# Reciprocal deviation ahead of the last bounding, and the largest hidden value taken from the sums in PSUM

### Which function is being tuned?

```python
# x: (2, 512, 128), ctx: (2, 154, 96), all float32
def bitnet_linear(x, W, b):                      # ternary weights, int8 activations
    w_scale = jnp.maximum(jnp.mean(jnp.abs(W)), 1e-05)
    qW = jnp.sign(W) * (jnp.abs(W) > 0.5 * w_scale)
    i_scale = jnp.maximum(jnp.max(jnp.abs(x)), 1e-08) / 127.0   # largest of the WHOLE input
    qx = jnp.clip(jnp.round(x / i_scale), -128.0, 127.0)
    return jnp.einsum('...i,oi->...o', qx, qW) * (w_scale * i_scale) + b

x = x + cross_attention_16_heads(layernorm(x), ctx)             # stage 1
x = x + silu_gated_ffn(layernorm(x))                            # stage 2, layernorm "2"
# stage 3, layernorm "3": BitNet cross attention
fused = bitnet_linear(layernorm(x), W_txt, b_txt)
for Wa, ba in ((W_att0, b_att0), (W_att1, b_att1)):
    kv = bitnet_linear(image_embeds, Wa, ba); k = concat([kv, kv])
    attn = softmax(fused @ k.T / sqrt(128))
    fused = fused + 0.1 * attn @ k
h = relu(bitnet_linear(concat([fused, mean of image_embeds]), W_f1, b_f1))   # 512 wide
x = x + bitnet_linear(h, W_f2, b_f2)             # needs the largest value of h first
# stage 4, layernorm "4": attention with q, k, v, o mixed from 16 experts per token
x = x + routed_attention(layernorm(x))
```

### What does the change do?

`ln_batch(2, 0)` moves ahead of the whole last group's bounding, and VectorE computes its statistics before it converts the FFN weights instead of after. In stage 3 GpSimd takes eight low parts, waits for the first level's scaled probabilities, takes the other eight, and waits for those of the second level before it starts on OEl. All four OEh copies of ScalarE move to the end of the first level. The eight sums of f1 get a PSUM bank each; VectorE reduces two banks at a time straight from PSUM, and gets the largest of h from the largest sums by one multiply and add with the bias (`hmx`), then a reduction over the eight columns. ScalarE computes `f1b` and takes each pair of banks after VectorE has reduced it. Three short holds are added in stage 1 and those of f1 are moved.

```diff
-        max_bank = [7, 6, 6, 2, 6, 6]
+        max_bank = [7, 6, 6, 2, 6, 2]
...
-                if v == NU * (NI - 1) + 2:
+                if v == NU * (NI - 1) - 1:
                     ln_batch(2, 0)
...
-            for e in range(6, E):
+            for e in range(6, 8):
+                weight_low(e)
+            pool.wait_ge(S("p1n"), B)
+            for e in range(8, E):
                 weight_low(e)
             for e in range(0, E, 4):
+                if e == 0:
+                    pool.wait_ge(S("p1n"), 2 * B)
                 pool.wait_ge(S("o_hi"), e // 4 + 1)
...
-            out_high(0)
-            out_high(1)
+                if l == 0:
+                    for q in range(4):
+                        out_high(q)
+            act.wait_ge(S("bn_avg"), 1)
+            act.wait_ge(S("osc"), 5)
+            for k in range(FC):
+                last = act.activation(f1b[:, k, :], bank(7, B, k * B), ACT.Identity, bias=bfc[:, k:k + 1], scale=osc[:, 5:6])
+            last.then_inc(S("f1b"), 1)
             act.wait_ge(S("f1b"), 1)
             for n in range(B * FC):
                 b, k = divmod(n, FC)
-                act.wait_ge(S("h_sum"), n + 1)
-                act.activation(HT[:, k, b * T:(b + 1) * T], bank(n % 4), ACT.Relu, bias=f1b[:, k, b:b + 1],
+                act.wait_ge(S("sum_max"), n // 2 + 1)
+                act.activation(HT[:, k, b * T:(b + 1) * T], bank(n), ACT.Relu, bias=f1b[:, k, b:b + 1],
                                scale=osc[:, 5:6]).then_inc(S("h"), 1)
-            out_high(2)
-            out_high(3)
...
             ffn_step(0, 0)
+            hold_clock(5, 2)
             turn_heads_sum(3)
+            hold_clock(5, 3)
             turn_heads(1)
+            hold_clock(5, 2)
             project(1)
...
-            for k in range(FC):
-                pe.matmul(bank(k), WQT[5][:, 2 * k, :], unshift[:, :], start=True, stop=False)
+            def hidden_shift(n):
+
+                pe.matmul(bank(n), WQT[5][:, 2 * (n % FC), :], unshift[:, :], start=True, stop=False)
+
+            for n in range(4):
+                hidden_shift(n)
 
             pe.wait_ge(S("qa"), 1)
             for k in range(FC):
-                last = shifted(bank(5, B, k * B), WQT[5][:, 2 * k + 1, :], QA[:, :])
+                last = shifted(bank(7, B, k * B), WQT[5][:, 2 * k + 1, :], QA[:, :])
             last.then_inc(S("bn_avg"), 1)
-            hold_clock(6, 2)
+            for n in range(4, 7):
+                hidden_shift(n)
             for n in range(B * FC):
                 b, k = divmod(n, FC)
                 pe.wait_ge(S("qx4"), b + 1)
-                if n >= 4:
-                    pe.wait_ge(S("h"), n - 3)
-                    pe.matmul(bank(k), WQT[5][:, 2 * k, :], unshift[:, :], start=True, stop=False)
-                pe.matmul(bank(k), WQT[5][:, 2 * k, :], integers(QX[:, b * T:(b + 1) * T]), start=False, stop=True).then_inc(S("h_sum"), 1)
-            hold_clock(7, 8)
+                if n == 7:
+                    pe.wait_ge(S("f1b"), 1)
+                    hidden_shift(7)
+                pe.matmul(bank(n), WQT[5][:, 2 * k, :], integers(QX[:, b * T:(b + 1) * T]), start=False, stop=True).then_inc(S("h_sum"), 1)
+            pe.wait_ge(S("h"), 1)
+            hold_clock(0, 8)
+            pe.wait_ge(S("h"), 3)
             spread_rows(5)
-            pe.wait_ge(S("h"), B * FC)
...
-            ffn_weights()
             ln_stats_batch(2, 0)
+            ffn_weights()
             normalise(2)
...
             quantise(QA[:, :], avg[:, :], 4, S("qa"))
+            v.tensor_tensor(osc[:, 5:6], isc[:, 4:5], wsc[:, 5:6], ALU.mult).then_inc(S("osc"), 1)
             for b in range(B):
                 sl = slice(b * T, (b + 1) * T)
                 quantise(QX[:, sl], FT[:, sl], 4, S("qx4"))
-            link(v.tensor_tensor(osc[:, 5:6], isc[:, 4:5], wsc[:, 5:6], ALU.mult))
-            v.wait_ge(S("bn_avg"), 1)
-            for k in range(FC):
-                last = v.tensor_scalar(f1b[:, k, :], bank(5, B, k * B), osc[:, 5:6], bfc[:, k:k + 1], ALU.mult, ALU.add)
-            last.then_inc(S("f1b"), 1)
-            for n in range(B * FC):
-                b, k = divmod(n, FC)
-                v.wait_ge(S("h"), n + 1)
-                last = v.tensor_reduce(hmx[:, n:n + 1], HT[:, k, b * T:(b + 1) * T], AX.X, ALU.max)
-            link(last)
+            for n in range(0, B * FC, 2):
+                v.wait_ge(S("h_sum"), n + 2)
+                v.tensor_reduce(summax[:, n:n + 2], PS[:, n:n + 2, :], AX.X, ALU.max).then_inc(S("sum_max"), 1)
+            v.wait_ge(S("sum_max"), B * FC // 2)
+            v.wait_ge(S("f1b"), 1)
+            link(v.scalar_tensor_tensor(hmx[:, :].rearrange("p (b k) -> p b k", b=B), summax[:, :].rearrange("p (b k) -> p b k", b=B), osc[:, 5:6],
+                                        f1b[:, :, :].rearrange("p k b -> p b k"), ALU.mult, ALU.add))
             v.tensor_reduce(amax[:, 5:6], hmx[:, :], AX.X, ALU.max).then_inc(S("amax"), 1)
```

More of the change, by code:

```diff
@@ L220, in build @@
         f1b = eb("f1b", [R, FC, B])
+        summax = eb("summax", [R, B * FC])
         QT = WGf[:, :, :, :].rearrange("p a k c -> p (a k c)")[:, 0:NT * R]
@@ L612, in context_step @@
                 if n == 3:
-                    take_linear(1, IMG[:, :], 7, 3, (S("bn1"), 1), S("img"))
+                    take_linear(1, IMG[:, :], 7, 3, (S("bn1"), 1), S("vis"))
                 if n == 4:
                     act.wait_ge(S("sc"), 3)
-                    act.wait_ge(S("img"), 1)
+                    act.wait_ge(S("vis"), 2)
                     act.activation(QI[:, :], IMG[:, :], ACT.Copy, scale=rinv[:, 2:3], bias=MAGIC).then_inc(S("qx2"), 1)
@@ L675, in _ @@
                 if n % 2:
+                    act.wait_ge(S("h"), n + 1)
                     act.activation(HT[:, k, b * T:(b + 1) * T], HT[:, k, b * T:(b + 1) * T], ACT.Copy, scale=rinv[:, 5:6], bias=MAGIC)\
@@ L741, in turn, with hold_clock @@
                 return pe.transpose(dst, src, idn[0:n, 0:n])
+            def hold_clock(k, n):
+                for _ in range(n):
+                    pe.matmul(bank(k, R), ident[:, :], ident[:, :], start=True, stop=True)
             def ln_turn_batch(stage, b, k):
@@ L1053, in _ @@
                 context_step(c + 2)
-            def hold_clock(k, n):
-                for _ in range(n):
-                    pe.matmul(bank(k, R), ident[:, :], ident[:, :], start=True, stop=True)
             pe.wait_ge(S("x2"), B)
@@ L1393, in context_step @@
                 if t == 5:
-                    v.wait_ge(S("img"), 1)
+                    v.wait_ge(S("vis"), 2)
                     v.tensor_reduce(amax[:, 2:3], IMG[:, :], AX.X, ALU.max, apply_absolute_value=True).then_inc(S("amax"), 1)
@@ L1451, in _ @@
                         ternary(c)
+            ln_stats_batch(2, 0)
             ffn_weights()
-            ln_stats_batch(2, 0)
             normalise(2)
@@ L1547, in take_hidden @@
             def take_hidden(b):
+                v.wait_ge(S("h"), FC * (b + 1))
                 for k in range(0, FC, 2):
```

### What did one profiled run look like?

How to read it: one execution, slowest core, us unless ns; L and a number is a source line. 1 busy time by engine, 2 the same in 40 slices (tenths; PEclk the granted TensorE clock), 3 DMA queues, 4 the chain that set the end, 5 groups by cost and what they waited for, 6 DMA issues and landing times.

```text
span 292.0 us, 4133 instructions
## 1 busy us (share of the span) xinstructions
PE 245.1 (84%) x1250; PEld 174.0 (60%) x1250; DVE 222.2 (76%) x579; ACT 156.5 (54%) x396; POOL 166.4 (57%) x213
## 2 busy tenths in 40 slices
PE   0658699898878777769897898989999999998990
PEld 0525455545444447565564876767877877776770
DVE  6587587889735799684558859878888889889894
ACT  4034686566546525850708420756575666666780
POOL 5553088844594242395120480786767587766896
PEclk9995999999999999999979987999999999999997
DMA  6599300000000000000000000000000000000000
GB/s 202 99 285 290 81 4 0 0 2 0 1 0 2 0 0 0 3 0 0 3 0 0 2 0 0 2 0 1 0 2 2 0 0 2 1 0 18 12 18 27
DMA packets 16182, 7.75 MB, mean 27 GB/s; under 512 B 3041, under 2 KB 16033, under 8 KB 16161
## 3 DMA queue, kind: packets, MB, share of 16 engines
q1 hardware_dynamic: 14737, 6.40, 8.8%
q10 hardware_dynamic: 1424, 1.10, 1.2%
HBM read 6.97 MB, written 0.52 MB: 26 GB/s over the span
## 4 chain that ended last, share of the span: by engine, by line
PE 46%; DVE 26%; POOL 12%; ACT 7%; issue 4%; DMA 2%; SPq 1%; POOLq 0%; DVEq 0%; ACTq 0%
PE PS L1164 7%; PE PS L1165 7%; PE PS L1166 7%; PE PS L741 5%; POOL PT L406 4%; PE PS L867 3%; POOL ACP L463 2%; DVE ACO L1624 2%; DVE hmx L1543 2%; DVE mx L1317 2%; DMA rows_b<-in_L_xattn_bv 2%; POOL PO L473 2%; PE PS L853 2%; PE PS L820 2%; ACT YS L707 2%
## 5 line engine op out<-in xcount | busy, mean ns | idle before, releaser
L463 POOL TENSOR_TENSOR ACP<-ACP,YS 128x384 f32<-128x384 f32 x48 | 48.9, 1019 | 15.3 <-ACT YS L707 12.7
L707 ACT ACTIVATE YS<-PS,RW 128x384 f32<-128x384 f32 (+2 forms) x96 | 39.9, 473 | 26.8 <-PE PS L1166 21.7
L1621 DVE SCALAR_TENSOR_TENSOR ACD<-PS,RW,ACD 128x128 f32<-128x128 f32 (+2 forms) x88 | 41.5, 471 | 4.2 <-PE PS L1166 1.6
L1164 PE MATMUL PS<-WEh,XTh 128*128 128x512 f32 x96 | 42.2, 440 | 1.8 <-ACT YS L707 1.8
L406 POOL TENSOR_SCALAR PT<-PT 128x512 f32<-128x512 f32 x40 | 25.3, 632 | 27.0 <-ACT PT L551 24.9
L1165 PE MATMUL PS<-WEl,XTh 128*128 128x512 f32 x96 | 38.8, 404 | 0.0
L1166 PE MATMUL PS<-WEh,XTl 128*128 128x512 f32 x96 | 38.6, 402 | 0.0
L1317 DVE TENSOR_REDUCE mx<-PS 128x4 f32<-128x616 f32 x32 | 24.5, 792 | 9.7 <-PE PS L820 9.5
L551 ACT ACTIVATE PT<-PS 128x512 f32<-128x512 f32 x40 | 22.4, 597 | 9.0 <-PE PS L853 8.0
L1164 PEld LDWEIGHTS PS<-WEh,XTh 128*128 128x128 f32 x96 | 18.7, 195 | 6.2 <-ACT YS L707 2.2
L420 POOL TENSOR_TENSOR WEl<-WE,WEh 128x384 fp32r<-128x384 f32 x16 | 16.8, 1069 | 8.3 <-ACT WEh L576 8.3
(11 more groups left out here) (292 smaller groups left out, 568.9 us busy)
## 6 DMA issues: line engine op xcount, KB each, us to landing
WE<-in_L_ffn_q_proj SPq DMA_DIRECT2D x4, 256.0 KB, 4.8
WE<-in_L_ffn_k_proj SPq DMA_DIRECT2D x4, 256.0 KB, 4.9
WE<-in_L_ffn_v_proj SPq DMA_DIRECT2D x4, 256.0 KB, 5.1
OE<-in_L_ffn_o_proj SPq DMA_DIRECT2D x4, 256.0 KB, 4.6
X<-in_x SPq DMA_DIRECT2D x2, 256.0 KB, 3.1
WL<-in_L_xattn_W_f ACTq DMA_DIRECT2D x1, 512.0 KB, 4.8
out<-X SPq DMA_DIRECT2D x8, 64.0 KB, 1.5
WL<-in_L_xattn_W_f ACTq DMA_DIRECT2D x1, 256.0 KB, 4.9
```

The lines of the kernel that those rows point to most:

```text
L463: added = pool.tensor_tensor(acc, first, part(e), ALU.add)
L707: last = act.activation(YS[:, slot, base + off:base + off + z - a], bank(2 + n % RING, z - a, off), ACT.Copy, scale=w[:, t, e:e + 1])
L1164: pe.matmul(bank(k), xh, wh, start=True, stop=False)
L1621: ins = v.scalar_tensor_tensor(acc, src, w, acc, ALU.mult, ALU.add)
```

### What were the times without the change?

| what | us |
|---|---|
| median of three | 294.39 |
| profiled execution, its own time / its span | 294.13 / 292.0 |
| TensorE, VectorE, GpSimd, ScalarE busy | 245.1, 222.2, 166.4, 156.5 |
| GpSimd `vare` and `rstd` of layernorm 2, first batch (from 81.87) | 0.19 and 1.02 |
| GpSimd idle ahead of the last group's bounding (to 79.79) | 2.26 |
| TensorE L861 of the last group, starts, its length | 82.55, 1.08 |
| VectorE copy of 128x512 out of PSUM (L1520) | 0.68 |
| last exponential of the second batch, first level, ends (ScalarE L654) | 128.65 |
| VectorE computes `f1b`, four columns of bias (from 153.70) | 0.84 |
| first ScalarE relu of f1 starts | 154.57 |
| ScalarE rounds half of h (L676, from 162.24), four of 128x512 | 2.57 |
| GpSimd OEl, two of 128x512 (L436, from 160.63) | 2.50 |
| TensorE hold of six (L1059, from 148.59) | 2.80 |

### Did it help?

The edit saved 1.6% of the run time.

The changed kernel took 290.01 us (median of four, 289.08 to 290.94) against 294.69 us for the kernel before beside it (median of four, 293.9 to 296.34). The ratio is 0.9837 with a 95% interval of 0.9801 to 0.9873, that is 3.7 to 5.9 us saved. The profiled execution of the changed kernel took 290.94 us with a span (first to last instruction) of 289.2 us, against 294.13 and 292.0 us before. The part of the time that lies outside the span is thus shorter too: 2.1 to 2.2 us for the kernel before, 1.7 to 1.8 us for the changed one.

A forecast was written before the change was run, and what follows sets the result against it. Chains of waits, not full engines, were taken to bound the changed stretches, so cuts there should reach the end. 1.2 + 0.9 + 1.2 + 0.3 = 3.6 us, from 294.4 to 290.8 us, range 289.4 to 292.5.

The forecast's parts named there:

- Stage 1: Last group's bounding on GpSimd: moving the reciprocal deviation (about 1.4 us) into an earlier 2.26 us wait saves 1.2 us.
- Scaled probabilities: Stage 3, first level: second batch's scaling, with GpSimd idle, ends near 129.7 instead of 130.6; 0.9 us saved.
- Largest of h: Stage 3, hidden layer: four pair reductions from PSUM (5.0 us) end near 159.3, plus one small operation; 1.2 us saved.
- Quantising h: Stage 3: first two tiles no longer run beside GpSimd's OEl (1.57 us); ScalarE's half binds at 1.3; 0.3 us saved.
- The clock, the strongest way to end slower: TensorE granted 1.2 GHz through f1, f2 and first expert products: some 4 us return, about 295; slower by over 1%: 0.03.

### Why was the prediction right?

The forecast was 290.8 us, 3.6 us saved, and 290.01 us was measured against 294.69 us, with 3.7 to 5.9 us saved by the interval of the ratio. The cause is that three stretches of the chain that ended last became shorter by 1.45, 0.86 and 1.34 us, 3.65 together, and nothing behind them gave it back: from the first product of f2 to the end of the span it is 128.0 us, against 128.1 and 127.7 in two traces of the kernel before. With the stage 1 part put back the kernel took 292.21 us, with GpSimd's waits left out 291.31, and with the hidden layer's old form 290.65. Inside the traces the first two stretches returned to their old lengths, and the third to 11.15 of 11.28 us. One step failed, the quantising of h, and the close agreement of the sums (3.6 and 3.65) is luck in part. Stage 1 gave 0.25 us and the largest of h 0.31 more than forecast, and this made up for 0.40 less in quantising and 0.11 in small terms.

- **Stage 1, forecast 1.2, measured 1.45 (1.53 less 0.08 for three new holds).** The forecast was that the reciprocal deviation, about 1.4 us between two boundings, would fit into GpSimd's earlier idle time, and that TensorE's preceding product would bind a little. From the last write of the maxima to the last product with the values it was 8.70 us and is 7.17. The reason was right but not whole. With only the conversion of the FFN weights ahead of the statistics again, the distance was 7.63 us: 0.46 us of the gain comes from the swap on VectorE, which the forecast did not price. Before, that conversion ran beside a bounding, which took 1.10 instead of 0.62 us, and that bounding was on the chain. The moved deviation gave 1.07, not 1.2: the last product can start 1.0 us after the preceding one, and that one, starting at 82.55 us, puts it at about 83.6 and not at the forecast's 83.4.
- **Scaled probabilities, forecast 0.9, measured 0.86.** VectorE's scaling took 1.63 and 1.40 us beside GpSimd's low parts and takes 0.80 twice once GpSimd waits. Without GpSimd's waits the rows read 1.63 and 1.39 again. GpSimd had time to give: it finishes the low parts of the output weights (OEl) at 147.5 us, and TensorE first reads them at 254.7.
- **Largest of h, forecast 1.2, measured 1.51.** From the quantised average to the largest value it was 8.21 and is 6.70 us. 1.01 us is the earlier start (the first reduction begins 1.79 instead of 2.80 us after the average), because VectorE no longer waits for bias and relu. Then the reductions take 4.62 instead of 5.37 us, and the added multiply and add takes 0.26 back. Before, each reduction started 0.02 us after a relu ended, so they went at ScalarE's pace, one every 0.67 us. The forecast put the four pairs at 5.0 us, 0.4 too much, which is about the difference. It also counted on pairs being cheaper than single reductions. Over the whole stretch they were not: with eight reductions of one bank the distance was 6.74 us, as these start earlier (1.57 us after the average) and take 4.88 us. What pays is that the reductions stand directly behind the sums, not that they are taken in pairs.
- **Quantising h, forecast 0.3 saved, measured 0.1 lost.** This step failed. The forecast took ScalarE as free when the step size is ready, since before it was (its relus ended well ahead, and it even made two OEh copies in between). Now ScalarE may relu a pair only after VectorE has reduced it. Its eight relus take 5.46 us from 154.40, to 159.86, while VectorE starts to quantise at 159.51 and ScalarE only at 159.72. So the first product of f2 starts 1.72 us after VectorE's quantising instead of 1.62. With relu released bank by bank, or with the old order of the hidden layer, it was 1.48. The freed port was therefore worth 0.14 us and not 0.3, even with ScalarE in time: its first two pieces took 1.34 us, as forecast, but the product followed 0.14 us behind them, where it had followed VectorE's by 0.06. ScalarE's delay more than took the 0.14.
- **The spread of the largest value, no term in the forecast, 0.07 lost.** From the largest value to the start of quantising it was 1.45 us and is 1.52.
- **The clock, the strongest way to end slower, did not come from the change.** After the hidden layer's hold TensorE waited for the largest value and was still granted full clock: the window from 153 to 163 us reads 1.00 in the changed kernel.

The sum of the three stretches, 3.65 us, lies just below the measured interval, 3.7 to 5.9. The difference of medians, 4.7 us, holds 1.0 us more. Of this, 0.4 us lie outside the span from the first to the last instruction: 2.1 to 2.2 us before, 1.7 to 1.8 now. They stay at 1.7 to 1.8 with each part put back alone, so none of the parts alone causes them, and their cause is open. The remaining 0.6 us are within what runs of one program differ by: the kernel before took 292.74 to 296.34 us over all its runs, and two of its traces lost clock at different places. The shortest runs of the two kernels, at nearly the same mean granted clock (0.975 and 0.974), differ by 3.66 us, of which 3.3 lie inside the span. That fits 3.65 within a few tenths. One rival for part of the rest is not tested: the three holds in stage 1 stand just ahead of a projection which took 2.08 us at a lower clock in one trace of the kernel before and 1.16 in the other. No run puts the holds back alone, and none shows how often each kernel meets such stretches.

### What carries over to other kernels?

When a global maximum stands between two matmuls, take it from the raw sums before bias and activation, if a positive scale and an additive bias per row let it be carried over in one small operation; then look at the engine that does the activation, because it is now behind the reduction and may become the next to bind (here it started to quantise 0.21 us late). A short scalar job of a serial engine belongs into an earlier idle gap, and its input has to be moved up with it. Before an operation is put beside another engine's, look for a row whose single durations double there: giving way for 3 us on an engine with time left gained 0.86 us on the chain.

### What did the hardware show?

- **VectorE and GpSimd hold each other up, in both directions.** A 128x616 scaling on VectorE took 1.63 us beside GpSimd's subtractions and 0.80 alone. A bounding on GpSimd took 1.10 us beside VectorE's conversion of 1,152 integers and 0.62 alone, and the small `vare` of 128x4 took 0.61 instead of 0.20 in the same company. The Trainium skill, SBUF — State Buffer, under "Who interferes with whom", states that the two share a pair of ports under an exclusive lock, so that the later one waits for the whole instruction of the other. The traces agree in direction and nearly in size: the conversion ran from 76.31 to 77.06 us, and the bounding that started inside it at 76.44 ended 0.48 us late, where a wait for the conversion's end is 0.62.
- **A maximum straight from PSUM takes as long as one from SBUF:** a single reduction of 128x512 lasts 0.68 us from PSUM and 0.69 from SBUF. In a row of eight from PSUM one starts every 0.60 us, and 128x1024 over two banks takes 1.16 in a row of four, so a pair saves only about 0.06 us. How closely reductions from SBUF can follow each other no run shows: the eight there started 0.67 us apart, but so did the relus that they waited for.
- **TensorE's granted clock falls at places that differ between executions of the same program.** The hold of six took 2.80 us in one trace of the kernel before (146 to 153 us at 0.76) and 1.60 in another (1.00), where stage 1 at 30 to 54 us read 0.93 instead of 1.00 and the window of 90 to 95 us read 0.66 instead of 1.00. A single pair of traces would have put the hold's 1.2 us, 0.9 of it on the chain, to the change's account. The engine was busy with matmuls right ahead of the hold in both.
